# First attention: how the turned probabilities are shared between ScalarE and VectorE

### What is the reference?

```python
q = (Q @ W_q).reshape(B, Sq, NUM_HEADS, D_K).transpose(0, 2, 1, 3)
k = K @ W_k
v = V @ W_v
scores = jnp.einsum('bhqd,bkd->bhqk', q, k) / jnp.sqrt(jnp.float32(D_K))
scores = jnp.where(causal[None, None], scores, NEG_INF)
attn = jax.nn.softmax(scores, axis=-1)
out = jnp.einsum('bhqk,bkd->bhqd', attn, v)
return out.transpose(0, 2, 1, 3).reshape(B, Sq, NUM_HEADS * D_V) @ W_o
...
x = x + jnp.tanh(g_xattn[0]) * _L0_xattn_ref(_layernorm(x, axis=-1), ctx_1024, ctx_1024, ...)
```

### What does the change do?

Before, VectorE copies bank 4 and ScalarE bank 5, once for each pair. After, ScalarE copies banks 4 and 5 of pair 0 in one operation of 128 x 768 elements, in its old place in the order, and has no copy for pair 1; VectorE copies both banks of pair 1 in one operation, in its old place for pair 1, and has none for pair 0. The semaphores count pairs rather than banks.

```diff
                 # ScalarE
-                def pT(b0, p, pr):
-                    act.wait_ge(pT_mm, nth((b0 * QB + p) * 4 + 2 * pr + 2))
-                    act.activation(probsT[:, pr, 1, :], pT_bank[1][:, 0:BLK], ACT.Copy).then_inc(pT_odd, 1)
+                def pT(b0, p):
+                    act.wait_ge(pT_mm, nth((b0 * QB + p) * 4 + 2))
+                    act.activation(probsT[:, 0, :, :], banks[:, 4:6, 0:BLK], ACT.Copy).then_inc(pT_first, 1)
...
                     if there(b0, r):
-                        pT(b0, r, 0)
+                        pT(b0, r)
                     if there(b0, r + 1):
                         exp(b0, r + 1, 0, 0)
                         exp(b0, r + 1, 0, 1)
-                    if there(b0, r):
-                        pT(b0, r, 1)
...
                 # VectorE
-                def pT(b0, p, pr):
-                    dve.wait_ge(pT_mm, nth((b0 * QB + p) * 4 + 2 * pr + 1))
-                    dve.tensor_copy(probsT[:, pr, 0, :], pT_bank[0][:, 0:BLK]).then_inc(pT_even, 1)
+                def pT(b0, p):
+                    dve.wait_ge(pT_mm, nth((b0 * QB + p) * 4 + 4))
+                    dve.tensor_copy(probsT[:, 1, :, :], banks[:, 4:6, 0:BLK]).then_inc(pT_second, 1)
...
                         rowmax(b0, r + 1, 0)
-                    if there(b0, r):
-                        pT(b0, r, 0)
...
                         rowmax(b0, r + 1, 1)
                     if there(b0, r):
-                        pT(b0, r, 1)
+                        pT(b0, r)
...
                 # TensorE, turning the probabilities
-                        pe.wait_ge((pT_even, pT_odd)[h], nth(2 * u + pr))
+                        pe.wait_ge((pT_second, pT_first)[pr], nth(u + pr))
...
                 # TensorE, before the product with the values
-                    pe.wait_ge(pT_even, nth(2 * u + 2))
-                    pe.wait_ge(pT_odd, nth(2 * u + 2))
+                    pe.wait_ge(pT_first, nth(u + 1))
+                    pe.wait_ge(pT_second, nth(u + 1))
```

More of the change, by code:

```diff
@@ L229, in flamingo @@
         s_odd = counted("s_odd")
-        pT_mm, pT_even, pT_odd = counted("pT_mm"), counted("pT_even"), counted("pT_odd")
+        pT_mm, pT_first, pT_second = counted("pT_mm"), counted("pT_first"), counted("pT_second")
         pv_mm, o_high, o_low = counted("pv_mm"), counted("o_high"), counted("o_low")
```

### What did one profiled run look like?

How to read it: one execution, slowest core, us unless ns; L and a number is a source line. 1 busy time by engine, 2 the same in 40 slices (tenths; PEclk the granted TensorE clock), 3 DMA queues, 4 the chain that set the end, 5 groups by cost and what they waited for, 6 DMA issues and landing times. The chain is left out here.

```text
span 932.1 us, 22999 instructions
## 1 busy us (share of the span) xinstructions
PE 863.7 (93%) x6914; PEld 722.9 (78%) x6914; DVE 619.8 (66%) x2230; ACT 655.6 (70%) x1816; POOL 485.4 (52%) x989
## 2 busy tenths in 40 slices
PE   4899999999999999999999679996999996899996
PEld 3699989998899898989998556664899993566664
DVE  2466666666666666666665656654788875999994
ACT  3677777777777777777777448752555543899896
POOL 2655355535553555355544343362555524788883
PEclk9799999999999999999999989998999998999999
DMA  8200000000000000040000000000111100011001
GB/s 215 62 24 2 24 23 23 0 23 23 23 0 23 23 23 0 23 145 12 0 1 2 19 4 1 1 1 13 37 43 34 34 1 1 1 36 35 33 27 57
DMA packets 26548, 24.89 MB, mean 27 GB/s; under 512 B 5248, under 2 KB 25856, under 8 KB 26496
## 3 DMA queue, kind: packets, MB, share of 16 engines
q1 hardware_dynamic: 26208, 24.26, 8.5%
q10 hardware_dynamic: 288, 0.00, 0.0%
HBM read 20.06 MB, written 4.19 MB: 26 GB/s over the span
## 5 line engine op out<-in xcount | busy, mean ns | idle before, releaser
L391 POOL TENSOR_SCALAR probs<-probs,rowinv 128x128 f32<-128x128 f32 x256 | 95.2, 372 | 165.5 <-DVE rowinv L560 164.1
L466 ACT ACTIVATE probs<-probs,negmax 128x256 f32<-128x256 f32 x256 | 127.8, 499 | 0.0
L392 POOL TENSOR_SCALAR probs<-probs,rowinv 128x256 f32<-128x256 f32 x256 | 122.5, 478 | 0.0
L706 PE MATMUL banks<-ident,probs 128*128 128x128 f32 x768 | 109.0, 278 | 1.9 <-POOL probs L392 1.9
L560 DVE RECIPROCAL rowinv<-rowsum 128x4 f32<-128x4 f32 x128 | 22.5, 176 | 129.9 <-ACT probs L466 129.9
L554 DVE CUSTOM_DVE_ANT_0 probs<-banks,mask 128x256 f32<-128x256 f32 x256 | 107.3, 419 | 0.0
L693 PE MATMUL banks<-k_sb,q_sb 64*128 64x256 f32 (+1 forms) x1024 | 101.5, 338 | 3.3 <-ACT q_sb L457 2.6
L464 ACT ACTIVATE probs<-probs,negmax 128x128 f32<-128x128 f32 x256 | 100.6, 393 | 0.8 <-DVE negmax L554 0.8
L693 PEld LDWEIGHTS banks<-k_sb,q_sb 64*128 64x128 f32 x1024 | 85.5, 187 | 18.1 <-issue 11.6
L720 PE MATMUL banks<-probsT,v_sb 128*64 128x256 f32 (+1 forms) x1024 | 97.5, 332 | 1.3 <-DVE probsT L564 1.3
L706 PEld LDWEIGHTS banks<-ident,probs 128*128 128x128 f32 x768 | 87.3, 143 | 5.9 <-POOL probs L392 3.2
(11 more groups left out here) (241 smaller groups left out, 2435.5 us busy)
## 6 DMA issues: line engine op xcount, KB each, us to landing
x_all<-in_x_dram SPq DMA_DIRECT2D x16, 256.0 KB, 2.7
ctx_sb<-in_ctx_dram SPq DMA_DIRECT2D x16, 256.0 KB, 2.9
ctx<-in_ctx_dram SPq DMA_DIRECT2D x16, 256.0 KB, 2.6
out_dram<-x_all SPq DMA_DIRECT2D x16, 256.0 KB, 2.1
raw<-in_L_xattn_W_q_dram SPq DMA_DIRECT2D x1, 1024.0 KB, 7.5
raw<-in_L_xattn_W_o_dram SPq DMA_DIRECT2D x1, 1024.0 KB, 10.0
raw<-in_L_ffn_w_gate_dram SPq DMA_DIRECT2D x1, 1024.0 KB, 7.7
raw<-in_L_ffn_w_up_dram SPq DMA_DIRECT2D x1, 1024.0 KB, 10.2
```

What stands on the lines that cost most here:

```text
L391: pool.tensor_scalar(probs[:, r, 0:P], probs[:, r, 0:P], rowinv[:, r, 0:1], 1.0, ALU.mult, ALU.mult)
L392: pool.tensor_scalar(probs[:, r, P:BLK], probs[:, r, P:BLK], rowinv[:, r, 1:2], 1.0, ALU.mult, ALU.mult).then_inc(norm_done, 1)
L466: act.activation(probs[:, r, P:BLK], probs[:, r, P:BLK], ACT.Exp, bias=negmax[:, r, 1:2], scale=-1.0, accum_out=rowsum[:, r, 1:2]).then_in ...
L706: i = pe.transpose(pT_bank[h][:, n * P:(n + 1) * P], probs[:, r, c:c + P], ident[:, :])
```

### How long did it take before?

| | |
|---|---|
| median of 3 runs | 934.1 us (932.27 to 934.88) |
| the profiled execution: time, span | 933.85 us, 932.1 us |
| TensorE busy, share of the span | 863.7 us, 93% |
| ScalarE busy | 655.6 us, 70% |
| VectorE busy | 619.8 us, 66% |
| GpSimd busy | 485.4 us, 52% |
| copies of the turned probabilities, ScalarE (L471) | 128 of 483 ns |
| copies of the turned probabilities, VectorE (L564) | 128 of 554 ns |

### What was expected?

TensorE, busy 100.00 of 100.00 us, was taken to bound the first attention; a stop of 0.15 to 0.3 us in the third step of 15 batches adds 2.2 to 4.5 us to 934.1, giving 937.0 us, range 933.6 to 939.4.

### Did it help?

The kernel now needs 0.63% more time.

The changed kernel takes 939.4 us (median of 7 runs, 938.14 to 942.93) against 934.1 us before: a ratio of 1.0063, 95% interval 1.0045 to 1.008. That is 4.2 to 7.5 us slower, about 5.3 us by the medians. The profiled execution took 938.14 us with a span of 936.4 us.

The account below looks back on a forecast made before the run.

Parts of the forecast that it names:

- TensorE sets the pace, so merging saves nothing by itself: First attention: TensorE busy 100.00 of 100.00 us, so the fixed cost saved on ScalarE and VectorE buys nothing.
- The merged copy takes an estimated 0.82 us: ScalarE's copy of 768 columns: an estimated 0.82 us, 0.34 us more than the copy of 384 columns.
- It fits in three steps and is late in the third: ScalarE's merged copy fits under TensorE's projection in three steps; in the third it ends at 269.29, turning starts at 269.15.
- The stop is 0.15 to 0.3 us, 2.2 to 4.5 us in 15 steps, so 937.0 us: Third step: TensorE loses 0.15 to 0.3 us to late copy, signal and weight load; 15 batches make 2.2 to 4.5 us.
- TensorE does not wait for ScalarE's later work: ScalarE's queries' copy and exponentials of pair 1 come a little earlier, which TensorE does not wait for; no size given.
- VectorE's copy of pair 1 ends in time: VectorE's merged copy starts at 269.97 and ends at 271.09 at twice 0.56 us, before the values' product at 271.31.
- The rival, that hidden short stops for pair 1's copies go away: Pair 1's copies, ScalarE above all: 0.05 us saved in each of 64 steps would give 931 us; chance of faster 0.06.

### Why was the prediction right and where it was wrong?

The main cause of the measured outcome: in the third of each batch's four steps ScalarE reaches its copy of the turned probabilities of pair 0 late, behind the keys and values; the copy now takes 812 ns instead of 483, ends after TensorE's projection of the step before, and TensorE, which sets the pace of the first attention, stops. The third step grew from 8.00 to 8.33 us, 15 times, 5.0 us; the time grew by 5.3 us (934.1 to 939.4 us, ratio 1.0063, interval 1.0045 to 1.008). The merged copy put into the third step alone, 16 of 64, gave 939.68 us against 932.47 before: the whole loss. The third step was 8.25 us there, and the fourth 7.86 against 7.70.

- **TensorE sets the pace, so merging saves nothing by itself: right.** ScalarE and VectorE became less busy (78.42 to 76.91 us and 63.64 to 61.98 us in 100) and the kernel slower. VectorE's merged copy of pair 1 alone, which also takes one copy from ScalarE, left the time where it was (ratio 1.0, interval 0.9987 to 1.0014).
- **The merged copy takes an estimated 0.82 us: right**, 0.812.
- **It fits in three steps and is late in the third: right for this kernel.** The first, second and fourth steps kept 7.71, 7.71 and 7.70 us. The fourth did so only because TensorE came to it 0.33 us late, as told below, and the prediction did not see that.
- **The stop is 0.15 to 0.3 us, 2.2 to 4.5 us in 15 steps, so 937.0 us: too small, and this is the term that failed.** Measured were 0.33 us, 5.0 us in all, and 939.4 us. The prediction set the copy's end, 269.29, against the start of the turning's first matmul, 269.15, which is 0.14 us, and allowed at most 0.16 us more for the signal and the weight load together. In the kernel before, the weights for that matmul are loaded at 269.05, 0.10 us ahead of it, and this load is what waits. In the changed kernel it starts 0.12 us after the copy's end (269.88 to 270.00), which gives 269.29 + 0.12 - 269.05 = 0.36 us. With the merged copy in the third step alone it starts only 0.05 us after the copy's end (271.39 to 271.44), which gives 0.29 us, and the third step grew by 0.25: there the prediction's bounds for the stop would have held. So of the 0.33 us about 0.24 come from the copy's end, 269.29, against the load's old start, 269.05, and the rest is the way from the one to the other, which no row of the kernel before showed for this wait; why it is 0.12 us in one kernel and 0.05 in the other stays open. Where an engine stops is read at the instruction that waits, here the weight load; the direction came out right and the size short, 0.22 us in the middle of the bounds against 0.33.
- **TensorE does not wait for ScalarE's later work: wrong as a view of the kernel, without effect on this sum.** The prediction looked at the queries and the exponentials of pair 1, which do come earlier. The exponentials of the next pair 0, ahead of them, come about 0.3 us later in the third step, and TensorE waits for these in the fourth step, by way of VectorE's reciprocal and layer norm statistics and GpSimd's root (of the variance, for the next batch) and normalisation of the probabilities. That chain had nothing to spare before the change: TensorE's loads for the odd head started 0.05 us after its normalisation (274.95 to 275.00), and in 7 of 15 batches the fourth step was already 7.76 us instead of 7.65. In the changed kernel the added lateness is hidden, since TensorE is already 0.33 us late when it gets there. It showed when the first wait was removed: with ScalarE's copy of the next batch's turned values moved behind the merged copy the third step was 8.04 us, the fourth grew from 7.70 to 8.10 us, and the kernel took 940.72 us. With GpSimd's root moved behind the normalisation as well it took 933.7 us (ratio 0.9997, interval 0.9981 to 1.0014); with the root's move alone 937.03 us (1.0027, 1.0012 to 1.0043).
- **VectorE's copy of pair 1 ends in time: right.** It takes 0.96 us, less than the 1.12 allowed for it, and ends 0.37 us ahead of the product with the values.
- **The rival, that hidden short stops for pair 1's copies go away: not seen.** With ScalarE's copy of pair 1 taken away and pair 0 as before, the steps' lengths and the time stayed the same.

Open: the root's move alone came out below the changed kernel (1.0027 against 1.0063), while its steps account for 0.05 us less in the fourth and 0.02 in the third, about 1 us in 15 batches (most of it the stop of the fourth step that the kernel before had too); the two were timed beside different runs of the kernel before, and what the rest is the runs don't tell. The two kernels whose stop lies in the fourth step, the one with the copy of the values moved (ratio 1.01) and one with two single copies on ScalarE in place of the merged one (1.0091), lost 8.3 and 7.4 us by the medians, where their third and fourth steps, together 0.44 and 0.34 us longer, give 6.6 and 5.1 in 15 batches; their intervals are wide (1.0067 to 1.0133 and 1.0059 to 1.0122). Also open is the same move of the root on the kernel before, which was not run.

### What carries over to other kernels?

Where one engine is full, an operation on another engine is worth what it does to that engine's waits, step by step, not what it does to its own busy time; look for the step in which the helper starts latest, and add the whole longer operation there. Follow both ways out of it: what it releases itself, and the first operation queued behind it, through every engine down to the full one. Two ways that are late by the same amount cost once, so that removing one alone can bring little or nothing: here 940.72 us with one removed and 937.03 with the other, against 939.4 with none and 933.7 with both. Find both before judging a repair.

### What did the runs show that I had not expected?

- A load of weights that waits for ScalarE starts 0.12 us after the end of the copy in the changed kernel (269.88 to 270.00), but 0.05 us after it with the merged copy in the third step alone (271.39 to 271.44); behind GpSimd it is 0.05 us as well in the kernel before (274.95 to 275.00). In the kernel before ScalarE and VectorE start within 0.03 to 0.04 us of the end of the matmul or activation they wait for (TensorE's turning ends at 252.16 and ScalarE's copy starts at 252.19; oH is done at 250.05 and VectorE starts at 250.09).
- The matmuls' modelled ends cover most of a stop of 0.33 us. A batch of the changed kernel lasts 31.45 us (7.71 twice, 8.33 and 7.70), so 100 us hold 3.2 such stops, 1.05 us; TensorE's busy time shows 0.34 us less, its weight loads 0.87 us less.
